# Attention stage: the query's rotation is moved to VectorE alone, straight from the accumulator

**Profiler page.** One profiled execution on the slowest core, in us unless ns is written; L12 is line 12 of the kernel. 1 busy time (PEld: TensorE's weight loads), 2 busy tenths in 40 slices (PEclk: granted clock), 3 DMA queues, 4 the chain that ended last, 5 costly groups with the idle time before them and its releaser, 6 DMA issues.

```text
span 1377.5 us, 26325 instructions
## 1 busy us (share of the span) xinstructions
PE 1327.7 (96%) x8842; PEld 1255.7 (91%) x8842; DVE 828.9 (60%) x2037; ACT 687.7 (50%) x1507; POOL 422.5 (31%) x410
## 2 busy tenths in 40 slices
PE   8989998999999999999999999999999999999997
PEld 8988887899988899888999999999999999999996
DVE  5688887788878887544445455445445445445432
ACT  4654553788867666344344344344344344334432
POOL 1276674211101778741111111111111111111111
PEclk9999999999999999999999999999999999999999
DMA  8394003000001332443313313202313202210100
GB/s 268 134 196 81 0 0 110 15 0 0 0 9 44 80 98 66 140 112 94 74 23 90 75 23 93 65 13 82 75 22 93 66 15 84 70 21 7 12 9 9
DMA packets 92340, 84.93 MB, mean 62 GB/s; under 512 B 42828, under 2 KB 83208, under 8 KB 92024
## 3 DMA queue, kind: packets, MB, share of 16 engines
q1 hardware_dynamic: 47448, 70.14, 16.9%
q0 software_dynamic: 44544, 13.22, 6.6%
q10 hardware_dynamic: 288, 0.79, 0.2%
HBM read 56.90 MB, written 32.56 MB: 65 GB/s over the span
## 4 chain that ended last, share of the span: by engine, by line
PE 60%; DVE 1%; ACT 1%; issue 0%; POOLq 0%; DVEq 0%; ACTq 0%
PE O L945 13%; PE S L583 7%; PE S L584 7%; PE S L585 7%; PE O L946 7%; PE R L583 6%; PE R L585 6%; PE R L584 6%; PE X L875 1%; DVE gxlo L1600 0%; ACT gxhi L1151 0%; POOLq L95 0%; DVE hm L1666 0%; DVE mlo L1646 0%; ACT L1203 0%
## 5 line engine op out<-in xcount | busy, mean ns | idle before, releaser
L1797 POOL DMA_INDIRECT out_h<-ys,tix x69 | 145.8, 2113 | 630.9 <-DVE ys L1658 388.1
L945 PE MATMUL O<-wo,mhi 128*124 128x512 f32 (+3 forms) x792 | 280.7, 397 | 0.0
L946 PE MATMUL O<-wo,mlo 128*124 128x256 f32 (+3 forms) x792 | 221.8, 280 | 0.0
L583 PE MATMUL S<-gxhi,whi 128*128 128x374 f32 (+3 forms) x576 | 192.9, 335 | 6.6 <-DVE gxlo L1600 5.7
L584 PE MATMUL S<-gxlo,whi 128*128 128x374 f32 (+3 forms) x576 | 192.4, 334 | 0.0
L585 PE MATMUL S<-gxhi,wlo 128*128 128x374 f32 (+3 forms) x576 | 192.2, 334 | 0.0
L945 PEld LDWEIGHTS O<-wo,mhi 128*124 128x124 f32 (+3 forms) x792 | 146.4, 185 | 36.6
L583 PE MATMUL R<-gxhi,whi 128*128 128x374 f32 (+1 forms) x480 | 160.1, 334 | 0.0
L585 PE MATMUL R<-gxhi,wlo 128*128 128x374 f32 (+1 forms) x480 | 159.9, 333 | 0.0
L584 PE MATMUL R<-gxlo,whi 128*128 128x374 f32 (+1 forms) x480 | 159.7, 333 | 0.0
L1666 DVE TENSOR_TENSOR hm<-gl,S 128x374 f32<-128x374 f32 (+1 forms) x144 | 78.3, 544 | 129.2 <-ACT gl L1203 129.2
(11 more groups left out here) (268 smaller groups left out, 3172.3 us busy)
## 6 DMA issues: line engine op xcount, KB each, us to landing
wst<-in_w SPq DMA_DIRECT2D x16, 1368.0 KB, 8.3
wost<-in_wo SPq DMA_DIRECT2D x8, 1280.0 KB
xrows<-wst SPq DMA_DIRECT2D x1, 9275.0 KB, 48.3
pst<-in_patches SPq DMA_DIRECT2D x7, 864.0 KB, 6.0
gr<-xrows SPq DMA_DIRECT2D x24, 231.9 KB
out_h<-h SPq DMA_DIRECT2D x16, 276.0 KB
gr<-xrows SPq DMA_DIRECT2D x24, 115.9 KB
wst<-in_txt SPq DMA_DIRECT2D x8, 256.0 KB, 4.7
```

What stands on the lines that cost most here:

```text
L583: nc.tensor.matmul(o, ahi, xh, start=start, stop=False)
L945: nc.tensor.matmul(o, lh, wo2[0:hn, i].rearrange("p c n -> p (c n)"), start=i == 0, stop=False)
L946: ins = nc.tensor.matmul(o[:, 0:D], ll, wo2[0:hn, i, 0, :], start=False, stop=i == NH - 1)
L1797: pool.indirect_dma_start(out=out, out_offset=bass.IndirectOffsetOnAxis(tix[j][0:a, t:t + 1], 0), in_=(ys_first if first and j == 1 else y ...
```

**Starting point.**

| what | before |
|---|---|
| time, median of 3 runs | 1379.59 us (1378.97 to 1379.84) |
| the profiled execution's own time | 1379.34 us |
| its span | 1377.5 us |
| TensorE matmul busy, whole span | 1327.7 us (96%) |
| VectorE busy, whole span | 828.9 us (60%) |
| in the stretch 66 to 234 us (attention): TensorE, VectorE, ScalarE, GpSimd busy | 154.35, 144.37, 84.40, 113.63 of 168.00 us |
| granted TensorE clock in that stretch | 0.99 of full speed |

**Computes.**

```python
q = x @ Wq + bq;  k = x @ Wk + bk;  v = x @ Wv + bv          # x = layernorm(h)
def _rotate(z, cos_a, sin_a):                                  # pairs of channels
    r0 = cos_a * z0 + sin_a * z1
    r1 = -sin_a * z0 + cos_a * z1
wei = softplus(mask(_rotate(k) @ _rotate(q).T * c ** -0.5))    # no softmax
h = h + (wei @ v) @ Wp + bp
```

**Patch.** ScalarE no longer copies q out (zq is gone), and GpSimd no longer multiplies q by the cosines. In their place VectorE does four operations on q, each on one half and each reading the accumulator R: two add the bias and multiply by the cosines, two add the bias of the other half and multiply by the sines. VectorE takes xlo ahead of the sum kR instead of behind it. TensorE's matmuls for the next q wait for the four operations of the chunk before, since these read R. The way of k is the same as it was.

```diff
# TensorE, attention: before the matmuls of q
+                    if dst is R and not first:
+                        pe.wait_ge(s["rot_q"], c)
...
# ScalarE, attention: k alone is copied out
-                for z, src, bias, ps_done, z_done, rot in (
-                        (zk, S, bkt, s["k_ps"], s["zk_done"], s["kR_done"]), (zq, R, bqt, s["q_ps"], s["zq_done"], s["qR_done"])):
...
+                    i = nc.scalar.activation(zk[:, m, :], banks(S, T)[:, m, :], ACT.Identity, bias=bkt[:, m:m + 1])
...
# VectorE: the new helper for q
+            def turn_q(c, first):
+
+                dve.wait_ge(s["q_ps"], c + 1)
+                if not first:
+                    dve.wait_ge(s["qR_done"], c)
+                for k in range(KD):
+                    nc.vector.scalar_tensor_tensor(seqs(ra[1][:])[:, k], seqs(banks(R, T))[:, k], bqt[:, k:k + 1],
+                                                   cosq[:].unsqueeze(1).to_broadcast([P, SEQ, L]), ALU.add,
+                                                   ALU.mult).then_inc(s["rq_cos"], 1)
+                for k in range(KD):
+                    ins = nc.vector.scalar_tensor_tensor(seqs(rb[1][:])[:, k], seqs(banks(R, T))[:, 1 - k], bqt[:, 1 - k:2 - k],
+                                                         sinq[:, k:k + 1, :].to_broadcast([P, SEQ, L]), ALU.add, ALU.mult)
+                ins.then_inc(s["rot_q"], 1)
...
# VectorE, attention
-                turn(c, 0, zk, sinT, s["zk_done"], s["kR_done"], s["rot_k"], first)
-                turn(c, 1, zq, sinq, s["zq_done"], s["qR_done"], s["rot_q"], first)
+                turn_k(c, first)
+                turn_q(c, first)
+                ln_lo(dve, c + 1, 1 - u)
                 rotate(c, 0, s["rk_cos"], s["rot_k"], kR, s["kR_done"], first)
-                ln_lo(dve, c + 1, 1 - u)
                 rotate(c, 1, s["rq_cos"], s["rot_q"], qR, s["qR_done"], first)
...
# GpSimd, for each chunk
-                cosines(c, 0)
-                cosines(c, 1)
+                cosines(c)
```

More of the change, by code:

```diff
@@ L192, in fusion_kernel @@
         zk = sbuf(layers, "zk", [P, KD, T])
-        zq = sbuf(layers, "zq", [P, KD, T])
         ra = [sbuf(layers, f"ra{i}", [P, KD, T]) for i in range(2)]
@@ L284, in fusion_kernel @@
         bn_done mv_done ve_done mn_done rstd_done nb_done xn_done xT_done hi_done lo_done
-        k_ps q_ps v_ps zk_done zq_done rk_cos rq_cos rot_k rot_q kR_done qR_done v_done w_ps wa_done we_done wl_done
+        k_ps q_ps v_ps zk_done  rk_cos rq_cos rot_k rot_q kR_done qR_done v_done w_ps wa_done we_done wl_done
         wp_done ao_ps f_ps f_relu f_split f_down s_ps s_scan s_hi s_lo so_ps
@@ L1031, in attention @@
                     log_term(c - 1)
-                for z, src, bias, ps_done, z_done, rot in (
-                        (zk, S, bkt, s["k_ps"], s["zk_done"], s["kR_done"]), (zq, R, bqt, s["q_ps"], s["zq_done"], s["qR_done"])):
[L1034 to L1041, removed]
+                act.wait_ge(s["k_ps"], c + 1)
+                if not first:
+                    act.wait_ge(s["kR_done"], c)
+                for m in range(KD):
+                    i = nc.scalar.activation(zk[:, m, :], banks(S, T)[:, m, :], ACT.Identity, bias=bkt[:, m:m + 1])
+                i.then_inc(s["zk_done"], 1)
+                if first:
+                    embed_out(G - 1)
                 ln_hi(act, c + 1, 1 - u)
@@ L1322, in add_weighted, with seqs, turn_k @@
                 nc.vector.tensor_tensor(tiles(h, c), tiles(h, c), tok3(O), ALU.add).then_inc(s["res_added"], 1)
[L1324 to L1329, removed]
+            def seqs(a):
+                return a.rearrange("p k (b l) -> p k b l", b=SEQ)
+            def turn_k(c, first):
+                dve.wait_ge(s["zk_done"], c + 1)
                 if not first:
-                    dve.wait_ge(dst_done, c)
+                    dve.wait_ge(s["kR_done"], c)
                 for k in range(KD):
-                    ins = nc.vector.tensor_tensor(seqs(rb[i][:])[:, k], seqs(z[:])[:, 1 - k],
-                                                  sins[:, k:k + 1, :].to_broadcast([P, SEQ, L]), ALU.mult)
-                ins.then_inc(half_done, 1)
+                    ins = nc.vector.tensor_tensor(seqs(rb[0][:])[:, k], seqs(zk[:])[:, 1 - k],
+                                                  sinT[:, k:k + 1, :].to_broadcast([P, SEQ, L]), ALU.mult)
+                ins.then_inc(s["rot_k"], 1)
+            def turn_q(c, first):
+                dve.wait_ge(s["q_ps"], c + 1)
+                if not first:
+                    dve.wait_ge(s["qR_done"], c)
[7 more added lines that the diff above has]
+                ins.then_inc(s["rot_q"], 1)
             def rotate(c, i, cos_done, half_done, dst, dst_done, first):
                 dve.wait_ge(half_done, c + 1)
-                dve.wait_ge(cos_done, c + 1)
+                dve.wait_ge(cos_done, KD * (c + 1) if i else c + 1)
                 if not first:
@@ L1738, in ternary, with cosines @@
                 nc.gpsimd.tensor_scalar(wq, w, -1.0, None, ALU.max).then_inc(s["quant"], 1)
[L1740 to L1744, removed]
+            def cosines(c):
+                pool.wait_ge(s["zk_done"], c + 1)
                 if c:
[L1746 to L1750, removed]
+                    pool.wait_ge(s["kR_done"], c)
+                nc.gpsimd.tensor_tensor(ra[0][:].rearrange("p k (b l) -> p k b l", b=SEQ),
+                                        zk[:].rearrange("p k (b l) -> p k b l", b=SEQ),
+                                        cosT[:].unsqueeze(1).unsqueeze(1).to_broadcast([P, KD, SEQ, L]),
+                                        ALU.mult).then_inc(s["rk_cos"], 1)
             for c in range(NCH):
                 ln_rstd(pool, c + 2)
-                cosines(c, 0)
-                cosines(c, 1)
+                cosines(c)
                 if c == 0:
```

**Outcome.** Run time went down by 1.0%.

| | before | after |
|---|---|---|
| time, median | 1379.28 us (1377.49 to 1379.84, 4 runs) | 1365.17 us (1364.00 to 1365.78, 4 runs) |
| ratio, 95% interval | | 0.9895 (0.9883 to 0.9908) |
| the profiled execution's own time; its span | 1379.34; 1377.5 us | 1365.78; 1363.8 us |
| VectorE, ScalarE, GpSimd busy, whole span | 828.9, 687.7, 422.5 us | 820.6, 674.9, 401.3 us |
| first to last score chunk (start of ScalarE's first operation on the scores) | 77.38 to 231.73 us | 75.25 to 218.44 us |

The 15 chunk periods between those two starts took 154.35 us before and 143.19 us after: 10.29 and 9.55 us each, 11.2 us less in all. The first chunk, from ScalarE's first copy of k (65.2 us, then 66.3 us) to its scores, took 12.2 us before and 8.9 us after, 3.2 us less. That copy started 1.1 us later after, and what follows the last score chunk took 0.4 us less.

A forecast was written before the change was run, and what follows sets the result against it. The prediction took VectorE's path from k and q to xlo and qR to set the chunk period, with TensorE waiting 11.4 us. Taking 10 back from 1379.6 gave 1369.6; it predicted 1369.5 us, 1364 to 1376 in 8 cases of 10.

The forecast's parts named there:

- The slow pair is contention with GpSimd, and the new products escape it: VectorE's two sine products of q, 2.78 us beside GpSimd's cosine products, were read as contending for SBUF operands; accumulator reads replace them.
- Four products in 1.6 to 2.0 us, 0.40 to 0.50 each: VectorE's four new operations on q, estimated from a 584 ns accumulator-reading row, against 2.6 us for the old pair.
- ScalarE's copy leaves the path and saves 0.64 us a chunk: On the path to xlo and qR, VectorE's idling for ScalarE's copy of q goes, 10.2 us in all.
- xlo goes ahead of kR and comes 0.8 us earlier: In VectorE's order, taking xlo before kR brings xlo forward by another 0.8 us a chunk.
- 10 of the 11.4 us of TensorE's waits come back: In the attention stage, TensorE's waits for xlo (7.3 us) and qR (4.1 us) nearly all go, 10 us taken back.
- TensorE becomes the limit itself: In the attention stage, with nearly all its 0.6 to 0.9 us wait a chunk gone, TensorE's own work sets the limit.
- The gain reaches the end: Later stages start earlier and keep TensorE busy, so the 10 us should reach the kernel's end: 1369.6 us.
- The way to the other side, the new products slowed to over 0.75 us: VectorE's new operations slowed beside GpSimd, four taking 3 us or more: about 1383 us; chance of slower by over 0.2%: 0.06.

**Why the prediction was right.**

**The main cause.** VectorE's two sine products of q, both operands in SBUF, ran beside GpSimd's two cosine products and were slowed by GpSimd's work to a mean of 1314 ns, where the same operation on k took 476 ns. They stood on the path to xlo and qR, for which TensorE waited. Reading the accumulator took them out of that contention: changed alone, with ScalarE's copy, GpSimd's second product and the order left as they were, the two products fell to 499 ns and the kernel from 1380.00 to 1365.98 us, which is the whole gain of the change (1379.28 to 1365.17 us).

**Point by point.**

- *The slow pair is contention with GpSimd, and the new products escape it.* Right. With the operations of before and GpSimd's product of q merely held back until the sines were done, the sines fell to 662 ns and the time from 1379.26 to 1373.39 us. All 64 new products took 489 to 504 ns, also where GpSimd's product of k overlapped them; with the copy and the order kept alike, four products that read SBUF made 1373.75 us and four that read the accumulator 1365.27 us. The Trainium skill, "SBUF — State Buffer", section "SBUF: two separate sides", gives the rule: VectorE and GpSimd share a port pair, and a VectorE operation with two SBUF inputs and a GpSimd operation that reads SBUF shut each other out. Here the trace agrees for GpSimd's two-input products: in the chunk at 183 us of before these ran back to back from 182.71 to 185.21 us, and the first sine product of q, begun at 183.38, took 2.14 us and ended at 185.52. The second one began at 185.44, behind them, and took 0.72 us. GpSimd's product of q in the timeline of before, and VectorE's two sine products of q there (shortest, median and longest in ns; first and last start):

```profile
183.94 1.27 POOL L1747 TENSOR_TENSOR ra<-zq,cosq 128x552 f32<-128x552 f32 x1
```

```profile
L1333 DVE TENSOR_TENSOR rb<-zq,sinq x2: 715/1428/2142, 183.4 to 185.4; 128x276 f32<-128x276 f32 x2
```

- *Four products in 1.6 to 2.0 us, 0.40 to 0.50 each.* Right: 494 ns each, at the upper end, and 1.7 us for the four.
- *ScalarE's copy leaves the path and saves 0.64 us a chunk.* The idle time of 10.2 us did go, but its worth was not shown: with the copy put back and waited for, the kernel took 1365.27 us. Without the copy GpSimd's product of k starts together with VectorE's sines of k in every second chunk, and those sines grew from 13.9 to 21.4 us in all, which takes back 7.5 of the 10.2 us. The prediction did not have this term; that the forecast still came within 4.4 us is in part luck, since this missing loss stands against the gain that it put too low (below).
- *xlo goes ahead of kR and comes 0.8 us earlier.* True and worth nothing by itself: alone it gave 1380.64 against 1380.00 us, since the scores then waited 10.8 us for qR.
- *10 of the 11.4 us of TensorE's waits come back.* The mechanism was right, and of the matmuls' waits 9.8 us went (11.4 to 1.6). The time fell by more, 14.1 us, so this term was too small. The matmuls' ends are modelled and their row showed too little; the idle time ahead of the weight loads of mask and scores fell by 13.8 us (21.0 to 7.2), much nearer to what was gained. By the chunks, 11.2 us came from 15 periods (10.29 to 9.55 us) and 3.2 from the first chunk. There a single wait of 3.3 us fell to 1.6, and the rest is the clock: before, TensorE had stood since 70.6 us for xlo, and from 73.64 to 77.05 us the granted clock was 0.50, the lower of its two levels (1.2 of 2.4 GHz), so that the mask matmul and the 12 score matmuls took 0.55 and 2.92 us; after, at a granted clock of 1.00, they took 0.34 and 1.65, which is 1.5 us less. The prediction had no term for the clock.
- *TensorE becomes the limit itself.* Nearly: it is busy 151.89 of 156.00 us in the stretch after, but in every second chunk it still waits for VectorE's qR.
- *The gain reaches the end.* Right: what follows the last score chunk took 1145.8 us before and 1145.4 after.
- *The way to the other side, the new products slowed to over 0.75 us.* It did not happen; none took more than 504 ns.

What is left of the same cost lies with k: in every second chunk the sines of k take 1.87 us in place of 0.80, and TensorE's weight load then waits 0.45 us for qR. Putting the copy back took that away, but VectorE then waited 10.3 us for the copy; no run here removed the one without the other.

**What to carry to other kernels.**

When one operation takes three times as long as its twin of the same shape, look at what GpSimd does in the same microseconds before counting operations: moving one operand to the accumulator, or holding GpSimd back, can be worth more than removing work. Where matmul ends are modelled, the waits in the matmuls' row can show too little (here they fell by 9.8 us, those of the weight loads by 13.8, and the time by 14.1): read the weight loads' row and the period of the stage beside it. An order that seems to hold a wait (7.3 us for xlo here) is worth nothing while the next operand on the path comes no earlier.

**What the runs showed of the hardware that was not expected.**

- Which of the two engines pays goes by who starts first. In the kernel before, every sine product of q that overlapped one of GpSimd's products ended 0.30 to 0.31 us after such a product ended: in the chunk at 173 us these ended at 173.98 and 175.41 us, and the sines at 174.28 and 175.71. With GpSimd's product of q held back, kR began 0.22 to 0.25 us ahead of it in every chunk, kept its 0.72 us, and GpSimd's product took 1.59 to 1.62 us in place of 1.25 to 1.49. At about 0.1 us the recorded starts no longer decide it: of sine products recorded 0.10 us ahead of GpSimd, that of q in the first chunk of before took 2.89 us and those of k in later chunks 0.44.
- GpSimd's operations on the ternary weights, which read one tensor, slow VectorE too, but by less. In the chunk at 183 us of before the second sine of q took 0.72 us and kR 0.92 beside them, where 0.44 and 0.72 us are their times alone; no operation of the rotation that met these alone lost more than 0.3 us. In the chunk at 173 us kR kept its 0.72 us, and GpSimd's operation beside it took 1.22 us where it takes 0.47 to 0.48 in the kernel after. The rule of the Trainium skill's page "SBUF — State Buffer", section "SBUF: two separate sides", names any GpSimd operation that reads SBUF; the trace agrees that both kinds slow VectorE, and shows the long stalls, up to 2.89 us for one sine product, only where a two-tensor product was met.
- Contention is passed on rather than removed. When the sines of q alone left it, kR took 1508 ns in place of 849 beside GpSimd's second product. When the copy and that product both went, the sines of k took 709 ns in place of 476, since they now begin together with GpSimd's product of k; with the copy put back they took 475.
